# A fused token, attention and expert block: weight parts, front norm, position bias and last body in another order

## The chip, the cores and the metric

The kernel runs on one core of one Trainium2 chip. The metric is the time of one execution in microseconds (us), median of several runs. The engines of a core are TensorE (PE; PEld are its weight loads), VectorE (DVE), ScalarE (ACT), GpSimd (POOL) and SyncE (SP, which here only issues transfers). Each works through its own list in order and waits on semaphores.

## The reference

32 images of 96 x 96 pixels with 32 text rows each go through one transformer block, all in fp32:

```python
tok = patches @ W + b                                  # 36 patches of 768, to 256
h = layernorm(concat([cls, tok], 1) + pos) * gamma + beta
h = concat([h, txt], 1)                                # 32 x 69 x 256
x = layernorm(h)
q, k, v = (x @ Wq, x @ Wk, x @ Wv)                     # 16 heads of 64
scores = q @ k.T / 8 + table[bucket(key - query)]      # bias: 69 x 69 for each head
h = h + (softmax(scores) @ v) @ Wo
x = layernorm(h)
logits = x @ gate_w                                    # 8 experts, the two best kept
y = (silu(x @ Wu) * (x @ Wv)) @ Wo_expert              # each expert 256 to 64 to 256
h = h + sum(softmax(top2(logits)) * y)
```

## The kernel before

The 32 images are 8 groups of 4; a group has 4 x 69 = 276 columns. The dense products run as three products of rounded parts: each fp32 operand is cast to a high part, and a low part is the difference; `three` (L424 to L426) multiplies high by high, low by high and high by low. Weights are split in the kernel: the 17 *pieces* (8 for q, k and v, then 3 of the output matrix, 4 up, 2 down) are loaded by SP into four staging places that are used in turn, ACT casts the high part and DVE subtracts for the low part (`piece` on each engine, L660 and L816). A place is loaded again when its piece has been split.

The 16 heads of a group are 8 pairs, and the work is written as *bodies* b of 8 *slots* n, one pair a slot. Slot (b, n) runs, on TensorE, the scores of pair m + 2 (L533), the context product of pair m (L555), the dense jobs of `slot_jobs` (L62) and, between its first and second list, the transposes of pair m + 1's probabilities (L543). Body b works on the attention of group b, the norm and expert part of group b - 1 (*back*) and the token and first norm of group b + 1 (*front*). The dense jobs share three PSUM banks in turn, so each waits until the job three before it has been taken out. Body -1 has the slots 5 to 7 only, and a `tail` for the last group stands behind body 7.

The softmax of a pair passes the engines in this order: DVE adds the bias to the scores (L1115, PSUM bank of the scores is free then) and takes the maximum (L1120), POOL subtracts it (L1225), ACT takes the exponential (L712), DVE the sum (L1145) and its reciprocal, POOL multiplies (L1238), TensorE transposes, ACT copies the result out (L796).

The order is written out by hand. For ACT and DVE the tables `hi_at` and `lo_at` say in which slot piece i is cast and split: on ACT at the slot's end, on DVE ahead of the softmax sum. `front_stats` (DVE) and `power` (POOL) of the front norm stand in slot 3 behind the sum and the multiplication; `shift_of` and the row copies follow at the head of slot 4. The gate weights (`top2_keep`, `top2_weights`) are in slot 5. In slot 2 the row copies of the back norm stand ahead of the q and k copies.

The position bias is made at the start: one product of the table with a one-hot matrix gives a row of 137 relative positions for each head, DVE scales it into `RT8`, SP stores it 69 times into DRAM (`skewed`), and loads it back with a shifted stride as `bias`, heads 0 to 3 and then 4 to 15:

```python
def load_bias(i):
    sp.wait_ge(skew_stored[i], 16)
    rows = skewed[skew_heads[i]].rearrange("h q r -> h (q r)")[:, S - 1:S - 1 + S * (NREL - 1)]
```

The first score addition waits for the first of these loads, that of pair 2 for the second. `keep_clock` runs transposes without use. `select` is a 16 x 4 x 128 matrix that spreads gate weights over the rows of an expert.

Of the kernel before, what the change touches and what calls it, by code (L numbers as in the profile page):

```python
# [7 lines left out]
F32 = mybir.dt.float32  # L8
# [30 lines left out]
BUCKETS = 32  # L39
EPS = 1e-5  # L40
# [11 lines left out]
def slot_jobs(b, n):  # L52
# [18 lines left out]
    }[n]  # L71
    there = [[j for j in part if j[0] == "tok" or 0 <= j[1] < GROUPS] for part in (first, second)]
# [3 lines left out]
LAST = GROUPS - 1  # L76
# [48 lines left out]
def build(nc, xp, txt, wtok, btok, cls, pos, posx, gamma, beta, wqkv, wo, table, gatew, wup, wdown, onehot, h0, skewed, out):  # L125
    with ExitStack() as ctx:
# [9 lines left out]
        def pair_of(name, shape):  # L136
# [15 lines left out]
        affine_row = sb("affine_row", [1, 2, D])  # L152
# [7 lines left out]
        RT8 = sb("RT8", [HEADS, NREL])  # L160
# [41 lines left out]
        select_f = h_res[0][0:2 * E].rearrange("e t d -> e (t d)")[:, 0:FT * P].rearrange("e (t m) -> e t m", t=FT)  # L202
# [3 lines left out]
        onehot_sb = wo_part[0:BUCKETS, 0, 0:NREL]  # L206
        table_sb = wo_part[0:BUCKETS, 1, 0:HEADS]

        psS, psT, psC, psD = pb("psS", 2), pb("psT", 2), pb("psC", 1), pb("psD", BANKS)

        btok_loaded, affine_consts, cls_consts, table_consts, gate_const, wtok_loaded = map(
            sem, ("btok_loaded", "affine_consts", "cls_consts", "table_consts", "gate_const", "wtok_loaded"))
        ones_ready, affine_done, affine_ready = map(sem, ("ones_ready", "affine_done", "affine_ready"))
        rel_done, rel_ready, pos_ready = map(sem, ("rel_done", "rel_ready", "pos_ready"))
        skew_stored = [sem(f"skew_stored{i}") for i in range(2)]
        bias_loaded = [sem(f"bias_loaded{i}") for i in range(2)]
# [44 lines left out]
        skew_heads = (slice(0, 4), slice(4, HEADS))  # L261
# [27 lines left out]
        def group_rows(t, g):  # L289
# [3 lines left out]
            sem, ("tail_rows_dve", "tail_rows_act", "tail_lo", "tail_down", "tail_out"))  # L293
        tail_bank = [psS[:, 0, :], psS[:, 1, :], psT[:, 0, :]]
# [4 lines left out]
        def _(sp):  # L299
# [53 lines left out]
            sp.dma_start(Wtok[:, 3:6, :], wtok[:, 3:6, :]).then_inc(wtok_loaded, 16)  # L353
# [16 lines left out]
            def load_bias(i):  # L370
                sp.wait_ge(skew_stored[i], 16)
                rows = skewed[skew_heads[i]].rearrange("h q r -> h (q r)")[:, S - 1:S - 1 + S * (NREL - 1)]
                sp.dma_start(bias[:, skew_heads[i], :], rows.rearrange("h (q r) -> q h r", q=S)[:, :, 0:S])\
                  .then_inc(bias_loaded[i], 16)
# [933 lines left out]
```

## Time and profile before

| | us |
|---|---|
| median of 3 runs | 587.77 (587.35 to 588.27) |
| profiled execution | 586.41 |
| its span, first to last instruction | 584.7 |
| PE busy | 533.7 (91%) |
| DVE, ACT, POOL busy | 324.3, 291.7, 220.6 |
| mean granted TensorE clock | 0.972 |

The span is what the trace shows; the rest of the execution lies around it. Busy matmuls are modelled to their ends, so a busy PE may run at the lower of its two clock levels; the granted clock of a stretch tells.

### The profile page before, as it was taken

What the parts mean: (1) busy time and instruction counts of PE and PEld (TensorE: products, weight loads), DVE (VectorE), ACT (ScalarE), POOL (GpSimd) and SP (SyncE); (2) the same over time, 40 slices, a digit from 0 to 9 for tenths busy, and PEclk for the clock granted to TensorE, in tenths of its full rate; (3) what the DMA queues carried; (4) which work ended last, traced back from release to release, by engine and by line L of the source; (5) the groups of instructions that cost most, each with busy time, mean ns of one, the idle gap of its engine ahead of it and who ended that gap; (6) DMA issues with size and microseconds to landing.
All of it is one profiled execution on the core that took longest, in us unless ns stands there. A gap on an engine that the chain in (4) does not pass through costs nothing.

```text
span 584.7 us, 13866 instructions
## 1 busy us (share of the span) xinstructions
PE 533.7 (91%) x5500; PEld 490.2 (84%) x5500; DVE 324.3 (55%) x813; ACT 291.7 (50%) x700; POOL 220.6 (38%) x238
## 2 busy tenths in 40 slices
PE   8767778879999999999999999999999999989895
PEld 6667667778889989999989988998999988989785
DVE  3544654456545765375546764476546654646363
ACT  2235444435654555455554656355545555455322
POOL 4133333323452444444453345343444345325211
PEclk9979979989999999999999999999999999989799
DMA  8545112010001100020002000110001000100000
GB/s 259 82 136 145 48 46 65 19 37 12 10 1 49 48 11 1 15 74 18 1 1 71 26 11 1 37 59 12 1 10 41 11 2 2 40 1 2 2 20 19
DMA packets 15217, 21.12 MB, mean 36 GB/s; under 512 B 2432, under 2 KB 11538, under 8 KB 15122
## 3 DMA queue, kind: packets, MB, share of 16 engines
q1 hardware_dynamic: 14766, 19.65, 11.7%
q10 hardware_dynamic: 388, 0.59, 0.6%
q8 instruction: 44, 0.72, 0.5%
q14 instruction: 19, 0.16, 0.1%
HBM read 16.16 MB, written 5.13 MB: 36 GB/s over the span
## 4 chain that ended last, share of the span: by engine, by line
PE 63%; DVE 10%; POOL 10%; ACT 7%; issue 5%; SPq 3%; DMA 2%; ACTq 0%; DVEq 0%; POOLq 0%
PE psD L424 14%; PE psD L426 11%; PE psD L425 11%; PE psC L555 5%; PE psS L533 5%; PE psT L543 4%; PE psD L441 3%; PE psD L465 3%; POOL prob L1225 3%; POOL sT_lo L1182 3%; DVE sm L1145 2%; ACT PT L796 1%; POOL prob L1238 1%; PE psD L507 1%; DMA btok_rows<-btok 1%
## 5 line engine op out<-in xcount | busy, mean ns | idle before, releaser
L1238 POOL TENSOR_TENSOR prob<-prob,rc 69x552 f32<-69x552 f32 x64 | 70.8, 1106 | 186.9 <-DVE rc L1147 169.4
L424 PE MATMUL psD<-XT_hi,Wqkv_hi 128*128 128x276 f32 x384 | 126.2, 329 | 8.6 <-DVE tokx L837 3.3
L1225 POOL TENSOR_TENSOR prob<-prob,mx 69x552 f32<-69x552 f32 x64 | 72.5, 1132 | 118.8 <-DVE mx L1120 118.8
L426 PE MATMUL psD<-XT_hi,Wqkv_lo 128*128 128x276 f32 x384 | 113.6, 296 | 0.0
L425 PE MATMUL psD<-XT_lo,Wqkv_hi 128*128 128x276 f32 x384 | 113.5, 296 | 0.0
L424 PEld LDWEIGHTS psD<-XT_hi,Wqkv_hi 128*128 128x128 f32 x384 | 74.5, 194 | 15.6 <-DVE tokx L837 3.4
L425 PEld LDWEIGHTS psD<-XT_lo,Wqkv_hi 128*128 128x128 f32 x384 | 74.6, 194 | 0.0
L426 PEld LDWEIGHTS psD<-XT_hi,Wqkv_lo 128*128 128x128 f32 x384 | 74.3, 193 | 0.0
L1115 DVE TENSOR_TENSOR prob<-psS,bias 69x552 f32<-69x552 f32 x64 | 46.2, 722 | 49.9 <-PE psS L533 41.9
L712 ACT ACTIVATE prob<-prob 69x552 f32<-69x552 f32 x64 | 42.6, 666 | 39.9 <-POOL prob L1225 39.4
L1145 DVE TENSOR_REDUCE sm<-prob 69x8 f32<-69x552 f32 x64 | 45.9, 717 | 15.1 <-ACT prob L712 15.1
L533 PE MATMUL psS<-K,Q 64*69 64x69 f32 x1024 | 47.1, 232 | 5.4 <-DVE prob L1115 4.9
L543 PE MATMUL psT<-ident,prob 69*69 69x69 f32 x512 | 43.8, 229 | 8.5 <-POOL prob L1238 8.5
L555 PE MATMUL psC<-PT,V 69*64 69x69 f32 x1024 | 46.7, 234 | 4.2 <-ACT V L682 4.2
L682 ACT COPY V<-psD 69x512 f32<-69x512 f32 x64 | 37.2, 582 | 26.4 <-PE psD L465 25.7
L533 PEld LDWEIGHTS psS<-K,Q 64*69 64x69 f32 x1024 | 37.9, 141 | 14.8 <-issue 8.2
L543 PEld LDWEIGHTS psT<-ident,prob 69*69 69x69 f32 x512 | 41.0, 144 | 11.0 <-POOL prob L1238 9.8
L1120 DVE TENSOR_REDUCE mx<-prob 69x8 f32<-69x552 f32 x64 | 46.3, 724 | 2.2
L424 PE MATMUL psD<-XB_S,Wup_hi 128*128 128x276 f32 x128 | 40.5, 317 | 6.9 <-DVE act_f L863 5.4
L796 ACT COPY PT<-psT 69x552 f32<-69x552 f32 x64 | 39.1, 611 | 12.6 <-PE psT L543 9.4
L555 PEld LDWEIGHTS psC<-PT,V 69*64 69x64 f32 x1024 | 37.3, 140 | 9.6 <-ACT V L682 5.5
L781 ACT CAST ctxT_hi<-psC 128x276 fp32r<-128x276 f32 x64 | 24.7, 386 | 35.0 <-PE psC L555 35.0
(207 smaller groups left out, 1149.1 us busy)
## 6 DMA issues: line engine op xcount, KB each, us to landing
xt<-xp SPq DMA_DIRECT2D x9, 384.0 KB, 3.2
out<-act_f SPq DMA_DIRECT2D x7, 276.0 KB
stage<-wqkv SPq DMA_DIRECT2D x5, 384.0 KB, 4.9
h_res<-h SPq DMA_DIRECT2D x4, 276.0 KB
xt<-h SPq DMA_DIRECT2D x4, 276.0 KB
pos_rows<-posx SPq DMA_DIRECT2D x8, 128.0 KB, 2.9
text<-txt SPq DMA_DIRECT2D x8, 128.0 KB, 2.1
h<-txt SPq DMA_DIRECT2D x8, 128.0 KB
```

Source lines behind the costliest of these rows:

```text
L424: pe.matmul(out_ap, w[0], x[0], start=first, stop=False)
L425: pe.matmul(out_ap, w[0], x[1], start=False, stop=False)
L426: return pe.matmul(out_ap, w[1], x[0], start=False, stop=last)
L533: mm = pe.matmul(psS[0:S, h, at], Q[m % 2][r, at], K[m % 2][r, at], start=True, stop=True)
L543: mm = pe.transpose(psT[0:S, h, S * b:S * b + S], prob[m % 2][:, GB * h + b, :], ident[0:S, 0:S])
L555: mm = pe.matmul(psC[r, 0, at], V[m % 2][:, b, r], PT[:, h, at], start=True, stop=True)
L796: act.copy(PT[:], psT[0:S, :, 0:COLS]).then_inc(probsT_ready, 1)
L1115: dve.tensor_tensor(prob[m % 2][:].rearrange("p (h b) k -> p h b k", h=2), psS[0:S, :, 0:COLS].rearrange("p h (b k) -> p h b k", b=GB), bi ...
L1120: dve.tensor_reduce(mx[m % 2][:], prob[m % 2][:], AX.X, ALU.max).then_inc(max_ready, 1)
L1145: dve.tensor_reduce(sm[m % 2][:], prob[m % 2][:], AX.X, ALU.add).then_inc(sum_ready, 1)
L1225: pool.tensor_tensor(pr[:], pr[:], mx[m % 2][:].unsqueeze(2).to_broadcast((S, 2 * GB, S)), ALU.subtract).then_inc(shifted, 1)
L1238: pool.tensor_tensor(pr[:], pr[:], rc[m % 2][:].unsqueeze(2).to_broadcast((S, 2 * GB, S)), ALU.mult).then_inc(probs_ready, 1)
```

## The change

The bias is no longer stored and read back. A one-hot matrix of 128 rows (4 keys x 32 buckets) and a table copied four times onto a cleared diagonal give the bias of four keys in one product; 18 products write it in its final order, and three ACT copies scale it into `bias`. `btok` comes as a row beside gamma and beta and is spread by a row product, no longer by a broadcast transfer; these rows are loaded ahead of the first half of `Wtok`, and the first token product takes the second half first. `select` is built in a staging place, and stays at 16 rows.

Weight piece i is now cast and split in slot i - 5 counted from (0, 0): on ACT behind the context copy and ahead of the dense copies, on DVE at the slot's end. The front statistics move to slot 3's middle, POOL's power ahead of its multiplication, the gate weights to the end of slot 4, their rounding to slot 5's head, and ACT's high parts 2 and 3 of slot 7 stand between the q and k copies. In the last body the row copies of slot 2 stand behind the exponential, the `xb` transposes open slot 3, and slot 6 makes all of its gate products behind the transposes of the last pair.

```diff
+LAST = GROUPS - 1
+KEYS = P // BUCKETS
...
+    if b == LAST and n == 2:
+        second = v
+    if b == LAST and n == 3:
+        first = [("xb", k, 0), ("xb", k, 1)] + first
+    if b == LAST and n == 6:
+        first, second = [], v + [("wT", k, 0)] + [("mix", k, i) for i in range(FT)]
...
-        select_f = h_res[0][0:2 * E].rearrange("e t d -> e (t d)")[:, 0:FT * P].rearrange("e (t m) -> e t m", t=FT)
+        select_f = stage[0:2 * E, 1, 0:FT * P].rearrange("e (t m) -> e t m", t=FT)
...
-        later = {**{(0, n): [6 + n] for n in range(SLOTS)}, (1, 0): [14], (1, 1): [15], (1, 2): [16]}
-        hi_at = {(-1, 5): [3], (-1, 6): [4], (-1, 7): [5], **later}
-        lo_at = {(-1, 6): [3], (-1, 7): [4], (0, 0): [5, 6], **{k: v for k, v in later.items() if k != (0, 0)}}
+        split_at = {divmod(i - 5, SLOTS): i for i in range(3, len(pieces))}
...
+            load_text(0)
             sp.dma_start(onehot_sb, onehot).then_inc(table_consts, 16)
-            sp.dma_start(table_sb, table).then_inc(table_consts, 16)
-            load_text(0)
-            for i in range(3):
-                load_piece(i)
+            load_piece(0)
+            sp.wait_ge(table_cleared, 1)
+            for i in range(KEYS):
+                sp.dma_start(table_sb[BUCKETS * i:BUCKETS * i + BUCKETS, HEADS * i:HEADS * i + HEADS], table)\
+                  .then_inc(table_consts, 16)
+            sp.wait_ge(select_ready, 1)
+            load_piece(1)
+            load_piece(2)
...
-            sp.wait_ge(rel_ready, 1)
-            for i, heads in enumerate(skew_heads):
-                count = heads.stop - heads.start
-                sp.dma_start(skewed[heads, 0:S, :], RT8[heads].unsqueeze(1).to_broadcast((count, S, NREL)))\
-                  .then_inc(skew_stored[i], 16)
...
-            load_bias(0)
...
-            load_bias(1)
...
             pe.wait_ge(masks_made, 1)
-            keep_clock(22, psS[:, 1, :])
+            keep_clock(10)
             pe.wait_ge(ones_ready, 1)
...
+            pe.matmul(psS[:, 0, :], ones[:], affine_row[:, 0:2, :].rearrange("o a e -> o (a e)"), start=True, stop=True)
+            pe.matmul(psS[:, 1, 0:D], ones[:], affine_row[:, 2, :], start=True, stop=True).then_inc(affine_done, 1)
+            keep_clock(6)
             dense("tok", 0, 0)
-            pe.wait_ge(table_consts, 16 * 2)
-            pe.matmul(psC[0:HEADS, 0, 0:NREL], table_sb, onehot_sb, start=True, stop=True).then_inc(rel_done, 1)
             dense("tok", 1, 0)
-            keep_clock(8, psS[:, 1, :])
+            pe.wait_ge(table_consts, 16 * (1 + KEYS))
...
+            for c in range(-(-S // KEYS)):
+                at = KEYS * HEADS * (c % 8)
+                mm = pe.matmul(bias_bank[c // 8][0:S, at:at + KEYS * HEADS], onehot_sb[:, S - 1 - KEYS * c:2 * S - 1 - KEYS * c],
+                               table_sb, start=True, stop=True)
+            mm.then_inc(bias_done, 1)
...
-            keep_clock(36, psS[:, 1, :])
+            keep_clock(32)
...
+            act.copy(btok_rows[:], psS[:, 1, 0:D]).then_inc(btok_ready, 1)
             piece(0)
+            act.wait_ge(bias_done, 1)
+            for i in range(3):
+                lo, hi = 32 * i, min(32 * i + 32, S)
+                last = act.activation(bias[:, :, lo:hi], bias_bank[i][0:S, 0:HEADS * (hi - lo)].rearrange("p (k h) -> p h k", h=HEADS),
+                                      ACT.Copy, scale=1 / SCALE)
+            last.then_inc(bias_ready, 1)
...
-                    if back and n == 2:
+                    if back and n == 2 and b < LAST:
                         rows_back(b - 1, (0, 1)).then_inc(ln_out["back"], 1)
...
+                    if (b, n) in split_at:
+                        piece(split_at[b, n])
+                    if back and n == 5:
+                        gate_high_part(b - 1)
                     waiting = alive(m + 2)
...
                     for j in first:
                         dense(*j)
+                        if back and n == 7:
+                            high_part(b - 1, 2 if j[0] == "q" else 3)
...
-                    if back and n == 7:
-                        high_part(b - 1, 2)
-                        high_part(b - 1, 3)
+                    if back and n == 2 and b == LAST:
+                        rows_back(b - 1, (0, 1)).then_inc(ln_out["back"], 1)
...
-            dve.wait_ge(rel_done, 1)
-            dve.tensor_scalar(RT8[:], psC[0:HEADS, 0, 0:NREL], 1 / SCALE, None, ALU.mult).then_inc(rel_ready, 1)
...
+                    if back and n == 5:
+                        top2_low_part(b - 1)
+                    if front and n == 3:
+                        front_stats(b + 1, (tile,))
...
-                    if back and n == 5:
-                        top2_keep(b - 1)
-                        top2_weights(b - 1)
                     for j in before_sum[len(first):]:
                         dense(*j)
-                    for i in lo_at.get((b, n), ()):
-                        piece(i)
...
-                    if front and n == 3:
-                        front_stats(b + 1, (tile,))
...
+                    if back and n == 4:
+                        top2_keep(b - 1)
+                        top2_weights(b - 1)
+                    if (b, n) in split_at:
+                        piece(split_at[b, n])
...
-            pool.wait_ge(btok_loaded, 16)
+            pool.wait_ge(btok_ready, 1)
...
+                    if front and n == 3:
+                        power("front", b + 1)
                     if front and n == 2:
                         tok_power(b + 2)
...
-                    if front and n == 3:
-                        power("front", b + 1)
```

On DVE, the slot (0, 1) of pair 1 was this, from one score addition to the next (`sm` and `rc` are the softmax sum and reciprocal, `Wqkv_lo` the low part of a weight piece):

```order
L1115 TENSOR_TENSOR prob<-psS,bias 69x552
L1120 TENSOR_REDUCE mx<-prob 69x8
L816 TENSOR_TENSOR ctxT_lo<-psC,ctxT_hi 128x276
L816 TENSOR_TENSOR Wqkv_lo<-stage,Wqkv_hi 128x768
L1145 TENSOR_REDUCE sm<-prob 69x8
L1147 RECIPROCAL rc<-sm 69x8
L1115 TENSOR_TENSOR prob<-psS,bias 69x552
```

The same slot on DVE now:

```order
L1124 TENSOR_TENSOR prob<-psS,bias 69x552
L1129 TENSOR_REDUCE mx<-prob 69x8
L827 TENSOR_TENSOR ctxT_lo<-psC,ctxT_hi 128x276
L1156 TENSOR_REDUCE sm<-prob 69x8
L1158 RECIPROCAL rc<-sm 69x8
L827 TENSOR_TENSOR Wqkv_lo<-act_f,Wqkv_hi 128x768
L1124 TENSOR_TENSOR prob<-psS,bias 69x552
```

The split has moved from ahead of the sum to behind the reciprocal. On ACT the same slot ended with the cast (`PT` and `V` are the transposed probabilities and values of the next context product):

```order
L781 CAST ctxT_hi<-psC 128x276
L676 COPY Q<-psD 128x276
L676 COPY K<-psD 128x276
L712 ACTIVATE prob<-prob 69x552
L796 COPY PT<-psT 69x552
L682 COPY V<-psD 69x512
L678 COPY vT<-psD 128x276
L660 CAST Wqkv_hi<-stage 128x768
```

And it is now, on ACT:

```order
L788 CAST ctxT_hi<-psC 128x276
L662 CAST Wqkv_hi<-act_f 128x768
L678 COPY Q<-psD 128x276
L678 COPY K<-psD 128x276
L714 ACTIVATE prob<-prob 69x552
L811 COPY PT<-psT 69x552
L684 COPY V<-psD 69x512
L680 COPY vT<-psD 128x276
```

The cast has moved ahead of the q copy. On DVE the slots 3 and 4 of body 2, from the softmax sum on, were (`st_front` to `ve_front` are the front statistics, `nm_front` the shift):

```order
L1145 TENSOR_REDUCE sm<-prob 69x8
L1147 RECIPROCAL rc<-sm 69x8
L885 BN_STATS st_front<-text 128x6
L888 BN_STATS st_front<-tokx 128x6
L891 BN_AGGR mv_front<-st_front 128x2 x2
L894 TENSOR_SCALAR ve_front<-mv_front 128x3
L966 TENSOR_TENSOR same<-same,earlier 92x192
L1001 SCALAR_TENSOR_TENSOR nm_front<-mv_front,rs_front 128x3
L1011 TENSOR_SCALAR xn_text<-text,mv_front,rs_front 128x256
L1115 TENSOR_TENSOR prob<-psS,bias 69x552
```

On DVE now, slot 3 of the same body from its score addition on:

```order
L1124 TENSOR_TENSOR prob<-psS,bias 69x552
L1129 TENSOR_REDUCE mx<-prob 69x8
L827 TENSOR_TENSOR ctxT_lo<-psC,ctxT_hi 128x276
L896 BN_STATS st_front<-text 128x6
L899 BN_STATS st_front<-tokx 128x6
L902 BN_AGGR mv_front<-st_front 128x2 x2
L905 TENSOR_SCALAR ve_front<-mv_front 128x3
L869 TENSOR_TENSOR logit<-psD,logit_a 92x24
```

The statistics have moved from behind the reciprocal to ahead of the logits.

## Rows read from the trace of the kernel before

**Rows 1.** Busy time by stretch, us; (x) instructions; PEclk granted clock, share of full.

```profile
core 0: us, PE busy (x) PEld busy (x) DVE busy (x) ACT busy (x) POOL busy (x), PEclk, DMA share, GB/s
0.00:33.25 33.25, 22.63 (x148) 19.24 (x148) 13.14 (x42) 8.60 (x18) 9.11 (x20) 1.00 0.62 159
33.25:44.36 11.11, 10.23 (x79) 9.30 (x81) 6.69 (x12) 4.72 (x10) 4.79 (x5) 0.69 0.50 156
44.36:83.18 38.82, 28.18 (x331) 24.95 (x330) 21.19 (x44) 19.73 (x43) 13.45 (x12) 0.93 0.29 82
83.18:114.28 31.10, 26.34 (x298) 24.49 (x297) 14.51 (x33) 16.58 (x39) 9.66 (x10) 0.98 0.17 49
114.28:145.99 31.71, 27.64 (x260) 25.80 (x261) 18.79 (x53) 13.44 (x32) 10.81 (x11) 0.89 0.08 22
185.23:210.01 24.78, 24.62 (x276) 23.11 (x277) 17.64 (x49) 13.29 (x31) 9.87 (x10) 1.00 0.15 46
176.66:496.38 319.72, 312.04 (x3359) 288.61 (x3361) 188.62 (x481) 174.61 (x425) 133.28 (x139) 1.00 0.08 23
496.38:584.70 88.32, 77.36 (x732) 71.39 (x732) 45.79 (x117) 35.66 (x87) 24.80 (x27) 0.93 0.05 14
```

**Rows 2.** Timeline of the start: start, duration, engine, line, operation, tiles, [idle before].

```profile
9.65 0.81 PE L441 MATMUL psD<-Wtok,xt 128*128 128x256 f32 x3
...
10.28 0.72 POOL L1172 TENSOR_TENSOR pos_rows<-pos_rows,btok_rows 128x256 f32<-128x256 f32 x1 [6.37 <-DMA btok_rows<-btok]
...
11.12 0.42 DVE L837 TENSOR_TENSOR tokx<-psD,pos_rows 128x256 f32<-128x256 f32 x1 [1.77 <-POOL pos_rows L1172]
...
12.36 0.28 DVE L1060 TENSOR_SCALAR RT<-psC 16x137 f32<-16x137 f32 x1
...
26.04 0.72 PE L533 MATMUL psS<-K,Q 64*69 64x69 f32 x16 [0.53 <-issue]
...
33.25 0.73 DVE L1115 TENSOR_TENSOR prob<-psS,bias 69x552 f32<-69x552 f32 x1 [8.03 <-DMA bias<-skewed]
```

**Rows 3.** Timeline of one slot of body 0, engines DVE, POOL and ACT.

```profile
52.51 0.69 DVE L1115 TENSOR_TENSOR prob<-psS,bias 69x552 f32<-69x552 f32 x1
...
54.04 1.11 POOL L1225 TENSOR_TENSOR prob<-prob,mx 69x552 f32<-69x552 f32 x1 [0.26 <-DVE mx L1120]
...
55.17 0.66 ACT L712 ACTIVATE prob<-prob 69x552 f32<-69x552 f32 x1 [2.56 <-POOL prob L1225]
...
57.88 0.96 DVE L816 TENSOR_TENSOR Wqkv_lo<-stage,Wqkv_hi 128x768 fp32r<-128x768 f32 x1 [3.57 <-ACT Wqkv_hi L660]
...
58.75 0.72 DVE L1145 TENSOR_REDUCE sm<-prob 69x8 f32<-69x552 f32 x1
...
59.62 0.69 DVE L1115 TENSOR_TENSOR prob<-psS,bias 69x552 f32<-69x552 f32 x1
```

**Rows 4.** Waits of TensorE from 114.28 to 145.99 us: total, times, longest.

```profile
PE psD L424 <- DVE tokx L837: 3.3, 1, 3.3
```

**Rows 5.** Waits of TensorE from 145.99 to 510 us, and a slot's timeline on DVE.

```profile
PE psD L424 <- DVE act_f L863: 5.4, 6, 0.9
PE psD L424 <- ACT Q L676: 1.4, 6, 0.2
PE psD L424 <- POOL sT_lo L1182: 1.1, 5, 0.2
...
202.37 0.18 DVE L858 TENSOR_TENSOR logit<-psD,logit_a 92x24 f32<-92x24 f32 x1 [1.62 <-ACT logit_a L690]
...
209.04 0.72 DVE L1001 SCALAR_TENSOR_TENSOR nm_front<-mv_front,rs_front 128x3 f32<-128x3 f32 x1 [0.76 <-POOL rs_front L1168]
```

**Rows 6.** Timeline, POOL and DVE, where both work at once.

```profile
45.93 2.11 POOL L1225 TENSOR_TENSOR prob<-prob,mx 69x552 f32<-69x552 f32 x1 [0.64 <-DVE mx L1120]
...
538.19 0.95 DVE L980 TENSOR_SCALAR keep<-rank 92x24 f32<-92x24 f32 x1
```

**Rows 7.** Timeline of TensorE in the last body.

```profile
516.91 0.46 PE L450 MATMUL psD<-ident,xn 92*128 92x92 f32 x3 [1.63 <-ACT V L682]
```

More of the change, by code:

```diff
@@ L122, with build @@
 RUNS_UPTO = [sum(len(RUNS[i]) for i in range(t % 2, t + 1, 2)) for t in range(XTILES)]
-def build(nc, xp, txt, wtok, btok, cls, pos, posx, gamma, beta, wqkv, wo, table, gatew, wup, wdown, onehot, h0, skewed, out):
+def build(nc, xp, txt, wtok, btok, cls, pos, posx, gamma, beta, wqkv, wo, table, gatew, wup, wdown, onehot, h0, out):
     with ExitStack() as ctx:
@@ L391, in _ @@
                 if b == 0:
-                    for i in range(6, 9):
-                        load_piece(i)
+                    load_piece(6)
+                    load_piece(7)
                 if b < GROUPS:
@@ L397, in _ @@
                     copy_txt(b + 1)
+                if b == 0:
+                    load_piece(8)
                 if b == 1:
-                    for i in range(15, len(pieces)):
+                    for i in range(14, len(pieces)):
                         load_piece(i)
@@ L404, in _ @@
                 if b == 0:
-                    for i in range(9, 11):
-                        load_piece(i)
+                    load_piece(9)
+                    load_piece(10)
                 if b + 2 < XTILES:
@@ L410, in _ @@
                     load_piece(11)
+                    load_piece(12)
                 if b + 2 < GROUPS:
@@ L413, in _ @@
                 if b == 0:
-                    for i in range(12, 15):
-                        load_piece(i)
+                    load_piece(13)
             for t in range(TILES):
@@ L436, in dense @@
                 if kind == "tok":
-                    if g == 0:
-                        pe.wait_ge(wtok_loaded, 32)
                     pe.wait_ge(x_loaded[int(g == 1)], 16 if g < 2 else 16 * g)
-                    for kt in range(KT):
-                        mm = pe.matmul(ps[:, 0:D], xt[int(g == 1)][:, kt, :], Wtok[:, kt, :], start=(kt == 0),
-                                       stop=(kt == KT - 1))
+                    for i, kt in enumerate((3, 4, 5, 0, 1, 2)):
+                        if g == 0 and i % 3 == 0:
+                            pe.wait_ge(wtok_loaded[kt // 3], 16)
+                        mm = pe.matmul(ps[:, 0:D], xt[int(g == 1)][:, kt, :], Wtok[:, kt, :], start=(i == 0),
+                                       stop=(i == KT - 1))
                 elif kind == "xf":
@@ L781, in _ @@
                         act.copy(ctxT[0][:, m % PAIRS, :], psC[:, 0, 0:COLS]).then_inc(ctx_hi, 1)
+                    if (b, n) in split_at:
+                        piece(split_at[b, n])
+                    if back and n == 5:
+                        gate_high_part(b - 1)
                     waiting = alive(m + 2)
+                    if back and n == 7 and not first:
+                        high_part(b - 1, 2)
+                        high_part(b - 1, 3)
                     for j in first:
                         dense(*j)
+                        if back and n == 7:
+                            high_part(b - 1, 2 if j[0] == "q" else 3)
                         if waiting and (j[0] == "k" or (j[0], j[2]) == ("xf", 1)):
@@ L1102, in _ @@
                     behind_sum = [j for j in second if j[0] != "u"]
-                    if back and n == 2:
+                    if back and n == 2 and b < LAST:
                         shift_of("back", b - 1)
@@ L1259, in bucket_one_hot @@
 def bucket_one_hot():
-    table = np.zeros((BUCKETS, NREL), np.float32)
-    for i in range(NREL):
-        rel = i - (S - 1)
-        dist = abs(rel)
-        far = sum(dist >= edge for edge in (8, 12, 16, 23, 32, 46, 64))
-        table[(dist if dist < 8 else 7 + far) + (16 if rel > 0 else 0), i] = 1.0
-    return table
+    table = np.zeros((KEYS, BUCKETS, NREL), np.float32)
+    for key in range(KEYS):
+        for j in range(NREL):
+            rel = key + (S - 1) - j
+            dist = abs(rel)
+            far = sum(dist >= edge for edge in (8, 12, 16, 23, 32, 46, 64))
+            table[key, (dist if dist < 8 else 7 + far) + (16 if rel > 0 else 0), j] = 1.0
+    return table.reshape(KEYS * BUCKETS, NREL)
 def kernel(**inputs):
@@ L1302 @@
     h0 = nc.dram_tensor("h0", (BATCH, S, D), F32, kind="Internal").ap()
-    skewed = nc.dram_tensor("skewed", (HEADS, S, NREL), F32, kind="Internal").ap()
     out = nc.dram_tensor("out", (BATCH, S, D), F32, kind="ExternalOutput").ap()
-    build(nc, *args, h0, skewed, out)
+    build(nc, *args, h0, out)
     r = run_bass_kernel_spmd(nc, [arrays], core_ids=[0])
```

96 lines of the change are left out of this document (42 added, 54 removed).

## The prediction

> **What bounds the kernel now.** I read the stretches first [rows 1]. Their bounds are starts of the score addition (L1115), the first vector operation of a slot; T0 is pair 0's. The reader is to see three regimes. In the five whole bodies from 176.66 to 496.38 TensorE is busy for 312.04 of 319.72 us at a granted clock of 1.00: the matmuls are the bound, only the idle 7.7 us can be won. From 44.36 to 145.99 it is busy for 82.16 of 101.63 us and the clock falls to 0.89: a chain bounds these slots. Before 33.25 nothing is scored at all.
>
> Then the rows of the start [rows 2]. The first scores stand in PSUM at 26.04 + 0.72 = 26.76, but the addition starts at 33.25, after 8.03 us of idle time that a transfer ends: the bias, read back out of DRAM. The stretch behind it runs at a clock of 0.69 [rows 1], so partly at the lower of the two levels (1.2, not 2.4 GHz).
>
> Then one slot of body 0 [rows 3]: 52.51 to 59.62, 7.11 us. Its chain: addition and maximum 1.53 (to 54.04), POOL 1.11, exponential from 55.17, and then not the sum but the weight part: the split on DVE waits 3.57 us for ACT's cast, starts at 57.88, and the sum follows at 58.75. The next addition stands behind that.
>
> Then the waits [rows 4 to 6] and the last body [rows 7].
>
> **The change part by part.** The sum is made against the profiled execution, 586.41 us with a span of 584.7 (1.71 outside it). The median of the runs shown is 587.77, 1.36 above; the forecast adds both.
>
> *Start.* The skewed stores, the bias loads and the vector step that scaled the table row (0.28, of which 12.36 to 12.57, 0.2 us, on the path) go [rows 2]. 18 bias products come. No row shows this form: 16 score products took 0.72 [rows 2], so 18 take 0.8, or 1.6 if the 128-row form gets no overlap of two halves. They stand between the second token tile and the class transposes, in place of 8 filling transposes. Three ACT copies come, by the exponential (0.66 [rows 3]) 0.66 + 0.66 + about 0.15 = 1.5 us; ACT is busy for 8.60 of the first 33.25 us [rows 1]. Both end near 16 us, 10 us ahead of the first addition; if that cover were gone they would cost 3 us. The broadcast of `btok`, for which POOL waited 6.37 us and the token sum until 11.12, becomes a row product; the sum is then late only on the token product, which ended at 9.65 + 0.81 = 10.46 [rows 2]. It stays there: PE now makes 10 + 6 fillers and 2 row products ahead of it, `Wtok`'s first half is issued behind three rows. Gain 0.5. On SP four table loads and waits for the cleared table and for `select` come ahead of pieces 1 and 2; these parts are needed only at the second pair, so several us are spare: nothing. So T0 = 26.76 − 0.7 = 26.1 instead of 33.25: **7.15 us** (6 if the start gains nothing and 0.5 is lost, 9 if the token part speeds up).
>
> *Weight parts.* The cast moves ahead of the q copy, the split behind the reciprocal. The slot's chain becomes 1.53 + 1.13 (54.04 to 55.17) + 0.66 + a handover of 0.05 + sum and reciprocal 0.87 (58.75 to 59.62) + split 0.87 (57.88 to 58.75) = 5.11, with one more handover 5.15 [rows 3]. TensorE's own need is a second bound: 28.18 us at a clock of 0.93, 26.2 us for the five slots from 44.36 to 83.18 [rows 1]; five chains make 25.75. Two of these slots also carry the token and front statistics; I take 26.6 instead of 38.82: **12.2** (ends 9 and 13). The two slots before: 10.4 instead of 11.11, **0.7** (0 to 1; they contain the token tile, and shed the 0.69 clock). From 83.18 to 114.28 TensorE decides, 26.34 × 0.98 = 25.8; I take 26.2 instead of 31.10: **4.9** (3 to 5.3).
>
> Behind the split in DVE's queue stands the next addition. Loads are no new wait: a buffer is free at the end of one slot and wanted two slots on, some 11 us, and SP's queue has lost the skewed stores that clogged it.
>
> What is beside the split now is POOL's multiplication. The trace shows how such pairs meet [rows 6]: a subtraction that takes POOL 1.11 alone took 2.11 at 45.93, beside a split, and a vector step on 92x24 took 0.95 at 538.19, beside POOL. In the first kind POOL pays: 1.0 later, about 1.3 us into the next slot, where TensorE reaches the transposes after some 1.4. I cost it at nothing.
>
> The Trainium skill, page "SBUF — State Buffer", section "Who interferes with whom", says that a DVE instruction with two SBUF inputs and a POOL instruction that reads SBUF take a common port in turns, and that issue order decides who blocks. Both rows agree. The split is issued without a wait behind the reciprocal, POOL needs the semaphore first, so by the rule too POOL pays; the other order is a rival below.
>
> *The slots at 114.28 to 145.99* hold split and cast ahead of the token sum, which TensorE awaits for 3.3 us [rows 4]. Behind the change they are like the same slots of a later body, 24.78 at clock 1.00 [rows 1]: 31.71 − 24.78 = **6.9** (5 to 7).
>
> *Front norm.* The statistics move into a gap (1.62 us of idle time at 202.37, [rows 5]); POOL's power then follows early, not behind the multiplication, and the shift that waited at 209.04 is ready when its slot begins. That takes two us off the next additions, and with them the waits for `act_f` (5.4, 6 times) and for Q behind the row copy (1.4, 6 times). The high parts between q and k release POOL's low parts earlier: 1.1. In all 7.9 [rows 5]; I take **7.5** (0 to 8). Moving the gate weights one slot ahead costs DVE by estimate 1 us (2 beside POOL) before slot 5's addition, which is now 1 us earlier and in the slot of the output products: nothing.
>
> *Last body.* The row copies leave the q copies' way and `xb` moves behind the context products. The wait of 1.63 us before them goes [rows 7]. But ACT's two row copies now stand before the PT copy, which the next context product needs: by estimate 1.8 us of wait comes back. TensorE's lower level costs up to 77.36 × 0.07 = 5.4 here [rows 1]. I take **3** (−1.5 to 5.5).
>
> Sum: 7.15 + 0.7 + 12.2 + 4.9 + 6.9 + 7.5 + 3 = 42.35. 584.7 − 42.35 + 1.71 + 1.36 = 545.4: **545 us**.
>
> **The rivals.**
> 1. *The port turns the other way.* If POOL's multiplication starts first, each split waits up to 1.0 us [rows 6], in 9 to 14 slots: 554 to 559. For it: the 0.95 row. Against: both rows of the split's kind charge POOL. 11%.
> 2. *The steady waits only move.* The statistics, now ahead of the logits, may keep u late, as the late shift did: no 7.5, so 553. Against: they need less than the 1.62 us gap that they move into, by estimate. 11%.
> 3. *Loads become the loop.* Three buffers serve three slots; a load of L us makes a slot of (L + 5) / 3. Up to 10 us it is hidden; at 15 us it costs 1.5 in each of 14 slots, 21 us: 566. For it: the whole program now pulls the weights in a shorter time. Against: the DMA share was 0.29 and 0.17 there [rows 1]. 6%.
> 4. *Slower: the clock.* TensorE needs 10.23 × 0.69 = 7.1, then 26.2 and 25.8, together 59 us at the upper level from T0 to the third stretch's end. If the slots' short gaps held it at the lower level all through, it needs 59 more than the upper level takes: some 600. It decides against the change from 43 of 59 us on. For it: 0.69 and 0.89 in these stretches. Against: the 0.69 followed a long gap, and a stretch with more idle time (44.36 to 83.18) still has 0.93. 3%.
> 5. *It doesn't do what it says*: the table lands so late that the first addition waits for the bias. The products then end past 26 us; with a landing at 28 the start gains 2 to 3: 550. 3%.
>
> **How the numbers follow.** The forecast has 66%, its own range 538 to 551 (terms at half of their spread). With the rivals' 11, 11, 6, 3 and 3%. The range 537 to 558 takes in rivals 1, 2 and 5. Under 0.2% is about what a measurement here can't tell from none; all cases but the fourth lie far below 586.6, so faster 0.96, the same 0.01, slower 0.03.
>
> **What would show it.** The first addition at about 26 us, behind scores and not behind a DMA. Slots of body 0 at 5.1 to 5.3 us, with the split behind the reciprocal and POOL's multiplication at up to 2.1. Bodies of 62.7 to 62.9 us, down from 64.0, without the waits for `act_f`. In the last body one wait for V at the third context product. Wrong would be: splits of 1.9 us, idle ends put down to DMA of a weight stage, 64 us bodies, or a clock of 0.7 in body 0.

## The result, and the profile after

The changed kernel takes 545.53 us (median of 4 runs, 543.79 to 546.31), the kernel before beside it 588.02 us; the ratio of the means of the runs is 0.926, 95% interval 0.922 to 0.931. The forecast was 545 us. The profiled run took 543.79 us with a span of 542.0, 42.7 less than before, against a summed forecast of 42.35. That agreement is not what it seems: three of the seven terms are off by 2 to 5 us, and they cancel. That the total fits so closely is luck.

The same stretches as in [rows 1], cut at the same score additions (now L1124), in the profile after:

```profile
core 0: us, PE busy (x) PEld busy (x) DVE busy (x) ACT busy (x) POOL busy (x), PEclk, DMA share, GB/s
0.00:29.92 29.92, 23.95 (x149) 19.96 (x150) 13.20 (x41) 9.29 (x20) 9.46 (x21) 0.94 0.61 200
29.92:40.27 10.35, 10.35 (x109) 9.42 (x108) 6.66 (x12) 5.07 (x11) 5.25 (x5) 1.00 0.01 2
40.27:67.55 27.28, 24.19 (x312) 22.09 (x312) 21.19 (x44) 19.11 (x41) 15.72 (x13) 1.00 0.34 103
67.55:92.83 25.28, 25.26 (x290) 23.99 (x291) 14.79 (x32) 16.61 (x39) 11.69 (x10) 1.00 0.21 65
92.83:116.37 23.54, 23.39 (x266) 21.86 (x267) 19.65 (x53) 15.56 (x35) 9.87 (x10) 1.00 0.14 41
146.25:454.61 308.36, 307.57 (x3358) 287.91 (x3360) 193.60 (x480) 177.17 (x425) 134.16 (x139) 1.00 0.08 24
454.61:542.00 87.39, 76.88 (x732) 71.28 (x732) 45.85 (x117) 36.03 (x87) 24.86 (x27) 0.93 0.05 14
```

The reader is to see that TensorE's idle time is gone from the fourth to the sixth row: 0.02, 0.15 and 0.79 us are left there. Only the third row, the five slots of body 0, is still bounded by the chain (24.19 of 27.28 us busy), at full clock.

| stretch | forecast gain, us | measured |
|---|---|---|
| start, to the first score addition | 7.15 | 33.25 − 29.92 = 3.33 |
| two slots | 0.7 | 11.11 − 10.35 = 0.76 |
| five slots of body 0 | 12.2 | 38.82 − 27.28 = 11.54 |
| the four slots behind | 4.9 | 31.10 − 25.28 = 5.82 |
| the three slots with the token sum | 6.9 | 31.71 − 23.54 = 8.17 |
| from there to the last body (145.99 to 496.38, now 116.37 to 454.61) | 7.5 | 350.39 − 338.24 = 12.15 |
| last body and tail | 3 | 88.32 − 87.39 = 0.93 |

The first score addition, and the last of ScalarE's three bias copies:

```profile
29.92 0.73 DVE L1124 TENSOR_TENSOR prob<-psS,bias 69x552 f32<-69x552 f32 x1 [3.03 <-PE psS L531]
...
18.79 0.23 ACT L765 ACTIVATE bias<-psC 69x80 f32<-69x80 f32 x1
```

The addition waited 8.03 us for a transfer before, and now 3.03 us for the scores. In the program the scores wait for the bias in turn, but it is ready at 18.79 + 0.23 = 19.02 us, and they start at 29.06. No run puts the old way of the bias back; that its wait is gone is read from these rows alone.

One slot of body 0, timeline of VectorE, POOL and ScalarE (answers to [rows 3]):

```profile
45.37 0.72 DVE L1124 TENSOR_TENSOR prob<-psS,bias 69x552 f32<-69x552 f32 x1
...
46.93 1.11 POOL L1238 TENSOR_TENSOR prob<-prob,mx 69x552 f32<-69x552 f32 x1 [0.51 <-DVE mx L1129]
...
48.07 0.67 ACT L714 ACTIVATE prob<-prob 69x552 f32<-69x552 f32 x1 [0.54 <-POOL prob L1238]
...
48.77 0.72 DVE L1156 TENSOR_REDUCE sm<-prob 69x8 f32<-69x552 f32 x1 [1.57 <-ACT prob L714]
...
49.65 0.90 DVE L827 TENSOR_TENSOR Wqkv_lo<-act_f,Wqkv_hi 128x768 fp32r<-128x768 f32 x1
50.47 0.72 DVE L1124 TENSOR_TENSOR prob<-psS,bias 69x552 f32<-69x552 f32 x1
...
49.81 1.72 POOL L1253 TENSOR_TENSOR prob<-prob,rc 69x552 f32<-69x552 f32 x1 [1.77 <-DVE rc L1158]
```

The slot takes 5.10 us, forecast were 5.15. The sum follows the exponential directly, the split stands behind it without a wait, and the next addition starts where the split ends. The last row shows the price: POOL's multiplication, started 0.16 us behind the split, takes 1.72 instead of 1.11 us. The split keeps its 0.90. The Trainium skill, page "SBUF — State Buffer", section "Who interferes with whom", has the one that issues later wait; the two rows agree, and the time lost is 0.6, not the 1.0 of [rows 6].

### The profile page after: what moved, and what is told of

The parts are those of the page before. It is cut to its first block, busy times and chain, and to the rows that moved or that the text cites. A ratio compares the mean times of both kernels' runs of the same rounds, so it can differ in the third digit from the quotient of the medians.

```text
span 542.0 us, 13906 instructions
## 1 busy us (share of the span) xinstructions
PE 521.3 (96%) x5518; PEld 484.1 (89%) x5518; DVE 331.4 (61%) x812; ACT 296.8 (55%) x704; POOL 226.5 (42%) x239
## 4 chain that ended last, share of the span: by engine, by line
PE 80%; DVE 8%; POOL 4%; ACT 4%; issue 3%; DVEq 0%; ACTq 0%; POOLq 0%
PE psD L422 17%; PE psD L424 14%; PE psD L423 14%; PE psC L551 7%; PE psS L531 6%; PE psT L541 5%; PE psD L463 4%; PE psD L439 4%; POOL prob L1238 2%; PE psD L505 2%; DVE mx L1129 1%; DVE sm L1156 1%; DVE prob L1124 1%; PE psT L557 1%; PE psD L444 1%
## 5 line engine op out<-in xcount | busy, mean ns | idle before, releaser
L1253 POOL TENSOR_TENSOR prob<-prob,rc 69x552 f32<-69x552 f32 x64 | 77.7, 1214 | 140.1 <-DVE rc L1158 137.2
L422 PE MATMUL psD<-XT_hi,Wqkv_hi 128*128 128x276 f32 x384 | 124.9, 325 | 1.9 <-DVE XT_lo L827 1.5
L1238 POOL TENSOR_TENSOR prob<-prob,mx 69x552 f32<-69x552 f32 x64 | 71.0, 1109 | 119.5 <-DVE mx L1129 109.8
L423 PE MATMUL psD<-XT_lo,Wqkv_hi 128*128 128x276 f32 x384 | 112.3, 293 | 0.0
L1124 DVE TENSOR_TENSOR prob<-psS,bias 69x552 f32<-69x552 f32 x64 | 46.3, 724 | 60.5 <-PE psS L531 60.5
L424 PEld LDWEIGHTS psD<-XT_hi,Wqkv_lo 128*128 128x128 f32 x384 | 73.2, 191 | 0.0
L714 ACT ACTIVATE prob<-prob 69x552 f32<-69x552 f32 x64 | 42.7, 668 | 12.9 <-POOL prob L1238 12.3
L678 ACT COPY Q<-psD 128x276 f32<-128x276 f32 x64 | 25.0, 391 | 31.3 <-PE psD L424 31.0
```

The lines of the kernel that those rows point to most:

```text
L422: pe.matmul(out_ap, w[0], x[0], start=first, stop=False)
L423: pe.matmul(out_ap, w[0], x[1], start=False, stop=False)
L424: return pe.matmul(out_ap, w[1], x[0], start=False, stop=last)
L714: act.activation(pr[:], pr[:], ACT.Exp, scale=SCALE).then_inc(exp_done, 1)
L1124: dve.tensor_tensor(prob[m % 2][:].rearrange("p (h b) k -> p h b k", h=2), psS[0:S, :, 0:COLS].rearrange("p h (b k) -> p h b k", b=GB), bi ...
L1238: pool.tensor_tensor(pr[:], pr[:], mx[m % 2][:].unsqueeze(2).to_broadcast((S, 2 * GB, S)), ALU.subtract).then_inc(shifted, 1)
```

## Experiments

All kernels below are the changed kernel with one edit, or with several in the combined one. The stretches between the start and the last body repeat within 0.2 us where nothing else is said; the start and the last body differ from run to run, as told below. "Start" is the time of the first score addition. The kernel before, measured beside each set of runs, had medians of 586.88 to 588.02 us, so a difference of 1 or 2 us between medians of different sets says little; the ratios to the kernel before and the stretches of the profiles say more.

**More fillers ahead of the row products.** The start lost most of its gain, so the first theory was TensorE's clock. In the changed kernel, TensorE and VectorE in the start:

```profile
2.44 2.40 PE L557 MATMUL psT<-ident 128*128 128x128 f32 x10 [2.44 <-POOL ident L1203]
4.94 2.04 PE L621 MATMUL psS<-affine_row,ones 1*128 1x512 f32 x2
...
9.10 6.42 PE L439 MATMUL psD<-Wtok,xt 128*128 128x256 f32 x24
...
12.97 0.42 DVE L848 TENSOR_TENSOR tokx<-psD,pos_rows 128x256 f32<-128x256 f32 x1 [1.84 <-PE psD L439]
...
25.86 0.43 PE L423 MATMUL psD<-XT_lo,Wqkv_hi 128*128 128x276 f32 x1
```

```
-            keep_clock(10)
+            keep_clock(22)
```

> The first run of filling transposes is as long as before (22 instead of 10), nothing else differs from the changed kernel. Theory (the start fell short because TensorE reached the row products and the first token product at its lower clock): the halves of the token product take 379 ns instead of 634 ns, the row products 1.6 us instead of 2.9, the token sum on VectorE starts at about 11.8 us instead of 12.97, the first score addition at about 28.8 us instead of 29.92, the kernel is some 1.1 us faster than the changed one. Rival (the token product is late on its loads, or on the row products alone): 12 more fillers push everything behind them back, the token sum starts at 13 to 14.4 us and nothing is gained.

The same rows with 22 fillers:

```profile
2.44 4.12 PE L557 MATMUL psT<-ident 128*128 128x128 f32 x22 [2.44 <-POOL ident L1203]
6.48 1.12 PE L621 MATMUL psS<-affine_row,ones 1*128 1x512 f32 x2
...
8.68 5.35 PE L439 MATMUL psD<-Wtok,xt 128*128 128x256 f32 x24
...
9.46 0.62 DVE L931 TENSOR_TENSOR aT<-aT 32x256 f32<-32x256 f32 x1 [9.46 <-DMA aT<-pos]
...
11.47 0.42 DVE L848 TENSOR_TENSOR tokx<-psD,pos_rows 128x256 f32<-128x256 f32 x1
...
24.11 0.29 PE L423 MATMUL psD<-XT_lo,Wqkv_hi 128*128 128x276 f32 x1
```

The row products over 512 columns take 1.12 us instead of 2.04: the durations of 1.2 and of 2.4 GHz. More fillers make the products behind them *earlier*, which excludes the rival. The token sum comes 1.50 us earlier, the products of q and k run at 0.29 instead of 0.43 us, and the start ends at 27.05: 2.87 us of the missing 3.82.

What is left, 0.95 us, is the token product itself. Its last matmul with 22 fillers, and the token sum in the second profile of the combined version further below, which has the same 22 fillers:

```profile
11.05 0.38 PE L439 MATMUL psD<-Wtok,xt 128*128 128x256 f32 x1
```

```profile
11.79 0.42 DVE L858 TENSOR_TENSOR tokx<-psD,pos_rows 128x256 f32<-128x256 f32 x1 [1.40 <-PE psD L439]
```

The product ends at 11.43 us, and the sum starts 0.04 us behind it. In the kernel before it ended at 10.46. With 22 fillers it starts at 8.68 instead of 7.60: the row product of `btok` (0.52 us from its start to that of the next) and the 6 fillers (0.72) stand ahead of it, also at the upper level; that is 1.24 us, less 0.16 by which the row products in front of them end earlier. VectorE's class rows are late as well, they wait for `pos` until 9.46 us (7.67 before) and end at 11.33, but they aren't last: in the combined version VectorE waits 1.40 us for the product, and the first addition follows the sum by 15.58 us there and by 15.59 here.

The median of the four runs is 543.79, and the ratio to the kernel before is the changed kernel's 0.926: in the time of the whole kernel no gain is shown. Where the 2.87 us went in the profiled run is told at the last body.

The granted clock of the first 10 us reads 1.00 in both traces; only the durations, almost twice as long in the changed kernel, show the level there. From 25 to 29 us of the changed kernel it reads 0.58.

**More fillers ahead of the normed rows' transposes.**

```
-            keep_clock(32)
+            keep_clock(42)
```

> 42 instead of 32 filling transposes behind the class transposes, nothing else. Theory (q and k of the first pair run at the lower clock because TensorE stood idle for 1.07 us before the transposes of the normed rows and for 1.45 us behind them): the first idle time closes, the twelve q and k products take 0.29 us each instead of 0.43, the first score addition starts at about 28.5 us instead of 29.92. Rival (the 1.45 us of idle time right before q are enough, or the clock falls for what came before): the products stay at 0.43 us and the addition at 29.9 us.

q and k take 0.29 us each, as expected; the start ends at 29.16, not 28.5, because the token product itself ended 0.6 us later (sum at 13.57). Median 542.99 us. In seven profiles of kernels whose start is that of the changed one the first addition fell at 29.92, 30.21, 30.42, 30.44, 30.85, 30.96 and 31.31: the moment at which the clock rises is not fixed by the program. The Trainium skill, page "TensorE: Matmul & The Clock Gate", Part 1, calls this moment variable from run to run, and these rows agree. In all seven the q and k products take 0.43 us, in the four profiles with 22 or 42 fillers, or both, 0.29. Whether it is the idle time ahead of q that lets the clock fall isn't settled: 1.07 and 1.36 us were followed by 0.29 us products in the run with 22 fillers, 1.07 and 1.45 us by 0.43 in the changed kernel.

**High parts of slot 7 back behind the exponential.**

```
                     for j in first:
                         dense(*j)
-                        if back and n == 7:
-                            high_part(b - 1, 2 if j[0] == "q" else 3)
...
+                    if back and n == 7 and first:
+                        high_part(b - 1, 2)
+                        high_part(b - 1, 3)
```

> ScalarE's two high parts of slot 7 stand behind the exponential again instead of between the q and k copies, all else as in the changed kernel. Theory (the down products waited for the low parts, and the row of the weight loads shows that wait in full): slot 7 goes from 7.76 back to 8.6 us, the steady body from 61.65 to 62.5 us, the kernel loses 4.9 to 5.8 us. Rival 1 (the prediction's reading, from TensorE's own rows): 0.22 us per body, 1.3 us in all. Rival 2 (slot 7 was shortened by the earlier front norm): slot 7 stays at 7.76 us.

Slot 7 goes from 7.76 to 8.62 us, the long stretch from 338.24 to 342.83: 4.59 us; median 548.49. So 0.86 us per body, four times the reading of the forecast. The down products of the kernel before, TensorE, show why:

```profile
236.59 0.29 PE L426 MATMUL psD<-XB_S,Wdown_lo 128*128 128x276 f32 x1
237.09 0.39 PE L424 MATMUL psD<-XB_S,Wdown_hi 128*128 128x276 f32 x1 [0.22 <-POOL sT_lo L1182]
237.32 0.29 PE L425 MATMUL psD<-sT_lo,Wdown_hi 128*128 128x276 f32 x1
237.45 0.29 PE L426 MATMUL psD<-XB_S,Wdown_lo 128*128 128x276 f32 x1
237.82 0.39 PE L424 MATMUL psD<-XB_S,Wdown_hi 128*128 128x276 f32 x1
238.06 0.29 PE L425 MATMUL psD<-sT_lo,Wdown_hi 128*128 128x276 f32 x1
```

In a full stream the starts lie 0.13 us apart, and each product's bar of 0.29 covers the starts of the next two. Here they lie 0.50, 0.23, 0.13, 0.37 and 0.24 apart: 0.82 us more than 5 × 0.13, of which the idle column shows 0.22. The second hole has no idle mark at all, and each hole costs 0.1 us more behind its first product. The waits of the weight loads (PEld) over the same five bodies of the kernel before are the better column (total, times, longest):

```profile
PEld psD L424 <- DVE act_f L863: 5.6, 5, 1.1
PEld psD L424 <- POOL sT_lo L1182: 3.3, 9, 0.4
PEld psD L424 <- ACT Q L676: 2.2, 5, 0.4
```

```profile
PE psD L424 <- DVE act_f L863: 4.5, 5, 0.9
PE psD L424 <- ACT Q L676: 1.1, 5, 0.2
PE psD L424 <- POOL sT_lo L1182: 0.9, 4, 0.2
```

11.1 us against 6.5, by the weight loads' rows and by the matmuls' rows. None of these waits is left in the changed kernel, and the five bodies went from 319.72 to 308.36 us, by 11.36. The Trainium skill, page "Perfetto Trace Analysis", section "Identifying the Most-Contended Engine", warns that TensorE's matmul busy time is no good measure of how close a kernel is to its limit, because matmuls are pipelined, and points to the weight loads; this trace agrees, for waits too.

**Front norm back behind the sum.**

```
-                    if front and n == 3:
-                        front_stats(b + 1, (tile,))
...
                     if back and n == 1:
                         back_stats(b - 1)
+                    if front and n == 3:
+                        front_stats(b + 1, (tile,))
```

(on POOL the power likewise, back behind the multiplication)

> The front norm's statistics stand behind the reciprocal again and its power behind POOL's multiplication, all else as in the changed kernel (the gate weights stay one slot ahead). Theory (all that slots 3 to 5 gained comes from the front norm): slot 3 goes from 9.22 back to about 11.1 us, slots 3 to 5 together from 25.2 to 26.8 us, the steady body from 61.65 to 63.2 us, the kernel loses 9 to 11 us. Rival (part of it came from the gate weights, which now stand one slot ahead): the body goes to 62.3 us or less and the kernel loses under 5 us.

Slot 3 goes to 11.08 us, slots 3 to 5 from 25.23 to 26.77, and the waits of 0.9 and 0.2 us are back:

```profile
PE psD L422 <- DVE act_f L874: 4.4, 5, 0.9
PE psD L422 <- ACT Q L678: 1.1, 5, 0.2
```

The long stretch grows by 7.60 us; with the 4.59 of the high parts that is 12.19, the 12.15 gained there. So the gate weights, which stay a slot ahead, gave nothing that these sums show. The two runs bear the weight loads' column out: of the 11.1 us, 7.8 are waits for `act_f` and Q, and the five bodies grow by 7.61 us when the front norm goes back; 3.3 are waits for POOL's low parts, and they grow by 3.74 when the high parts do. The median is 555.62, 10.1 us more: the stretches of body 0 and 1 grow too, by 1.14, 2.54 and 1.84 us. The forecast had put all of these 5.5 us down to the weight parts.

**Cast and split back at their old places in the slot.**

```
+                    if (b, n) in split_at:
+                        piece(split_at[b, n])
                     if alive(m + 2):
                         dve.wait_ge(exp_done, m + 3)
...
-                    if (b, n) in split_at:
-                        piece(split_at[b, n])
```

(ScalarE's cast likewise, back to the slot's end)

> In each slot the cast of a weight part stands at the slot's end on ScalarE again and its split ahead of the sum on VectorE; which slot has which part, and everything else, is as in the changed kernel. Theory (the order of cast and split is what shortened the slots of body 0 and the two stretches behind): body-0 slots of 7.1 us instead of 5.1, the five slots from the third to the eighth score addition 38 us instead of 27.3, the token sum late again; with the front norm's share (5.5 us) left in place the kernel loses 20.8 us and stands at about 566 us. Rival (part of that gain came from the start, whose bias transfers and low clock are gone, or from the emptied SP queue): the same slots stay under 34 us and the kernel loses less than 15 us.

Median 569.62, 24.1 us more. Slots of body 0 take 7.12 us, with the old wait, and the token sum is awaited again:

```profile
51.03 0.96 DVE L827 TENSOR_TENSOR Wqkv_lo<-stage,Wqkv_hi 128x768 fp32r<-128x768 f32 x1 [3.57 <-ACT Wqkv_hi L662]
51.91 0.72 DVE L1158 TENSOR_REDUCE sm<-prob 69x8 f32<-69x552 f32 x1
```

```profile
PE psD L422 <- DVE tokx L848: 3.3, 1, 3.3
```

The rival is excluded: with the new start and the emptied SP queue the slots are as slow as before. The theory's 20.8 was too small. The four stretches from the first addition grow by 4.00, 8.70, 5.19 and 9.71 us. Granted clocks of 0.85 to 0.88 in three of them, 1.00 in the changed kernel, belong to it, and in this kernel each part sits in the changed kernel's slot, which for most parts is one later than before; how the surplus divides between the two isn't settled.

**Last body undone.**

```
-    if b == LAST and n == 2:
-        second = v
-    if b == LAST and n == 3:
-        first = [("xb", k, 0), ("xb", k, 1)] + first
```

(and with it the shift, the row copies and the gating part of slot 6)

> The last body's order is undone (rows, transposes of the normed rows, gating part), all else as in the changed kernel. Theory (one wait was traded for another and the rest is the clock behind the gap): the 1.5 us wait of the context product goes and waits of 1.6 and 0.4 us come back, TensorE's way from the scores of slot 1 to those of slot 5 takes 0.5 to 1 us longer at the same clock, the kernel is 1 us slower or the same. Rival (the prediction's value): 3 us slower.

Median 546.95 (544.68 to 549.36), 1.4 us more with overlapping runs. The waits are as expected (total, times, longest):

```profile
PE psD L442 <- ACT V L678: 1.6, 1, 1.6
...
PE psD L416 <- ACT Q L672: 0.5, 1, 0.5
```

2.1 us against 1.5 of the changed kernel. Neither 1 us nor 3 us is excluded by these medians, and the profiled run can't carry a finer verdict; the next rows say why. The last body's fourth slot, the same code behind the same 1.5 us wait, in the changed kernel, with 22 fillers, and with 42:

```profile
473.60:485.76 12.16, 11.05 (x107) 10.70 (x109) 5.57 (x16) 7.16 (x18) 3.04 (x3) 0.86 0.01 1
```

```profile
470.64:485.78 15.14, 14.03 (x107) 13.74 (x109) 5.42 (x16) 7.08 (x18) 3.28 (x3) 0.66 0.01 1
```

```profile
472.76:483.55 10.79, 9.68 (x107) 9.17 (x109) 5.42 (x16) 7.05 (x18) 3.04 (x3) 1.00 0.01 2
```

Granted clocks of 0.86, 0.66 and 1.00 make 12.16, 15.14 and 10.79 us of it. So ended the missing gain of the 22 fillers in its profiled run: 2.87 us won in the start, 2.98 lost here. In all there are seven profiles of this slot with the same instructions and nothing in the gap: five have a granted clock of 0.66 to 0.86, two of 1.00.

**The gap of the last body filled.** The cause of those clocks was still only argued. TensorE waits there for V:

```profile
PE psC L551 <- ACT V L684: 1.5, 1, 1.5
```

```
+                    if (b, n) == (LAST, 3):
+                        pe.wait_ge(ctx_lo, m)
+                        keep_clock(13, psC[:, 0, :])
                     if alive(m):
                         context(m)
```

> 13 filling transposes stand ahead of the last body's third context product, where TensorE waited for V for 1.5 us; nothing else differs from the changed kernel. Theory (the idle gap lets the clock fall for the slot behind it, for a time that differs from run to run: the same slot took 10.8, 12.1, 12.2 and 15.1 us in four kernels that agree there): the granted clock of the slot stays at 1.00, the slot takes 10.8 us, the kernel gains 1.4 us on the changed one's profiled run. Rival (the clock falls because of the products behind the gap): 12 us or more at 0.86 or less.

```profile
473.66:484.46 10.80, 10.80 (x113) 10.20 (x113) 5.78 (x17) 7.30 (x18) 2.65 (x3) 1.00 0.01 2
```

10.80 us at 1.00, and the profiled span is 540.3 us instead of 542.0. The median is 542.82 (541.77 to 545.33); the ratio to the kernel before, 0.924 (0.920 to 0.928), isn't clear of the changed kernel's 0.926. One profiled run with a clock of 1.00 would prove little, since two of the seven unfilled ones had it too; the combined version below adds two more, so it is three of three with fillers.

**Combined.** 22 and 42 fillers; in the last body ScalarE's row copies behind the V copy, which by estimate leaves 0.75 us of the gap, filled with 6 transposes; 4, 7 and 8 more in the gaps ahead of the last transposes, the last mix and the tail's gate transposes.

```
-                    if back and n == 2 and b == LAST:
-                        rows_back(b - 1, (0, 1)).then_inc(ln_out["back"], 1)
...
                     for j in second:
                         dense(*j)
+                        if back and n == 2 and b == LAST and j[0] == "vback":
+                            rows_back(b - 1, (0, 1)).then_inc(ln_out["back"], 1)
```

> The changed kernel with 22 and 42 filling transposes in the start, the last body's row copies on ScalarE behind the V copy instead of ahead of the PT copy, 6 fillers ahead of that context product, and 4, 7 and 8 fillers in the gaps ahead of the last transposes, the last gate mix and the tail's gate transposes. Theory: first score addition at 27.0 us (2.9 us earlier), 0.75 us less wait in the last body, 1.4 us of clock there and about 1 us in the tail: 539 us. Rival (the clock falls all the same): 542 to 544 us.

Median 539.53 us (538.38 to 541.78), ratio to the kernel before 0.919 (0.913 to 0.924). Start 27.85, fourth slot 10.22 at the upper level. Behind the last body's sixth score addition, where the other fillers stand, it took 47.74 us. In the changed kernel it was 48.07, but with the gap filled and none of these fillers 47.21: no gain of the expected 1 us is shown for them. To see whether this is more than luck, both were run again side by side:

> The changed kernel once more, side by side with the combined version. Theory (the moment at which the clock rises in the start, and how long it stays low behind the last body's gap, differ from run to run): all stretches from the first score addition to the last body repeat within 0.05 us, the first addition lands anywhere from 29.2 to 31.3 us and the last body's fourth slot takes 10.8 to 15.2 us; the median lies at 543 to 547 us and single runs spread over 3 us or more. Rival (both are fixed by the program): 29.92 and 12.16 us again.

> The combined version once more. Theory: first addition at 27 to 28 us, the last body's fourth slot at 10.2 us, median 539 to 540 us, 5 to 6 us under the changed kernel, and a narrower spread of single runs. Rival (the first result was luck with the clock): a median within 2 us of the changed kernel's.

The changed kernel took 544.05 us (543.10 to 546.12; start 30.44, fourth slot 12.12), the combined one 539.23 (538.52 to 539.71; start 27.36, fourth slot 10.22); ratios to the kernel before 0.926 (0.922 to 0.929) and 0.917 (0.914 to 0.921). That is 4.8 us; the spread was 1.2 us here against 3.0, but 3.4 in the combined version's first set, so the fillers don't end it. All stretches between start and last body repeat within 0.15 us.

## Why the prediction was right or wrong

*The chain of body 0* (12.2, measured 11.54) was read rightly: the slot of 5.15 came as 5.10, and the order alone makes it. POOL pays at the port, as costed. Why it pays was read too simply from [rows 6]. The split beside the subtraction of 45.93 is this row of the kernel before:

```profile
46.12 0.95 DVE L816 TENSOR_TENSOR Wqkv_lo<-stage,Wqkv_hi 128x768 fp32r<-128x768 f32 x1
```

It started 0.19 us behind POOL, and POOL paid all the same, so as far as the starts in the trace tell, "Both rows agree" doesn't hold here for the order of issue. In the changed kernel the split comes first in all seven such pairs of 768 columns, 0.16 us ahead; no run here turns that round. Two of the five slots, with the statistics, took 5.55 and 6.43, more than allowed for.

*The start* (7.15, measured 3.33) failed at "It stays there: PE now makes 10 + 6 fillers and 2 row products ahead of it". The instructions were counted at the durations of the old trace, but those stood behind 22 fillers and at the upper level: 2.87 us are the clock, 1.50 in the token product and what stands ahead of it and 1.37 in q and k. And the product doesn't stay there at the upper level either: the added row product and the 6 fillers were named, but given no price, and it ends at 11.43 instead of 10.46, which is the other 0.95. That the sum is late only on the token product held. That the bias products and the table hide behind the rest was right as well, with 19.02 us against the scores' 29.06, though the 18 products took 2.4 us (15.36 to 17.77 in the changed kernel) where the forecast had 0.8 or 1.6.

*The steady bodies* (7.5, measured 12.15) failed in the column: waits were summed from matmul rows, where pipelining covers part of each hole. The weight loads' own waits, 2.22 us per body, come within 0.1 of the 2.27 gained per body. The mechanism of both edits held; the term was mis-sized by 4.65 us.

*The three slots with the token sum* and *the four slots before them* (11.8, measured 13.99) were sized from the same slots of a later body and from TensorE's need, and fell better, since the front norm reaches back into body 0 and 1: taking it back cost 2.54 and 1.84 us there. That share was put in the wrong term.

*The last body* (3, measured 0.93) failed at the addend for the clock. "1.8 us of wait comes back" was near (1.5). But the new gap is followed by the lower level for a time that differs from run to run, so nothing was won back; with the gap filled, the stretch from the last body's first addition takes 540.3 − 455.07 = 85.2 us instead of 88.3. These are the 3 us that the term named, but 1.0 of them lies behind the sixth addition (48.24 to 47.21), a part that takes 47.2 to 48.4 us in the profiles without fillers there: that share lies within their spread and is luck as far as these runs show.

Of the rivals, the port turning the other way is excluded by splits of 0.90 us, waits that only move by the 12.15 us, loads as the loop by slots of 5.10 (three places are used in turn, the fourth takes one piece only), a late table by the bias that is ready 10 us ahead of the scores, and the slower side by the clock of 1.00 in the four stretches from 29.92 to 116.37. This last one's mechanism did act, in the start and in the last body, where it wasn't looked for.

## What to carry to other kernels

A forecast in which the sum fits can still be wrong term by term; compare stretch by stretch before believing it. Size TensorE's waits by the weight loads' rows, and take a product's duration only together with the clock level that the new order leaves it. Where work is moved ahead of the point at which the clock rose, or an idle gap of 1.5 us opens in the loop, price the stretch behind it at both levels; a dozen filler transposes are a cheap test.

## What the runs showed of the hardware

An idle gap of 1.5 us on TensorE was followed, in kernels with the same instructions there, by granted clocks of 1.00 to 0.66 in the next slot, a spread of 4.4 us; in five of seven profiles it was below 1.00, and with the gap filled in none of three. The granted clock of the changed kernel read 1.00 in the first 10 us, where the durations were those of 1.2 GHz. A VectorE split and a POOL multiplication that started 0.16 us behind it cost POOL 0.61 us and VectorE nothing; a split that started 0.19 us behind a POOL subtraction cost POOL 1.0 us.
